# A rebuilt front of a hybrid transformer layer: x in three transfers, part of the split on GpSimd, a store of the first group ahead of the rest

### Which function is being tuned?

```python
x = L0_attn_a_x                                   # (2, 1024, 256) float32
x = x + attn_a(layernorm(x), wq, wk, wv, wo)      # 32 heads of 8, 8 key heads, rope, causal softmax
x = x + ffn(layernorm(x), w_gate_up, w_down)      # silu(gate) * up, inner size 1024
x = x + attn_b(layernorm(x), Wq, bq, Wk, ...)     # 16 heads of 16, causal softmax
x = x + ffn(layernorm(x), w_gate_up, w_down)
return x
# inside attn_a:
q = (x @ wq).reshape(B, N, H, hd); k = (x @ wk).reshape(B, N, J, hd); v = (x @ wv).reshape(B, N, J, hd)
q, k = rope(q), rope(k)                           # k and v repeated for 4 query heads each
scores = einsum('bhqd,bhkd->bhqk', q, k) / sqrt(hd)
out = einsum('bhqk,bhkd->bhqd', softmax(where(causal, scores, -inf)), v)
return out.transpose(0, 2, 1, 3).reshape(B, N, D) @ wo
```

### What does the change do?

- x comes in three transfers (tile 0, tiles 1 to 3, tiles 4 to 7) instead of two of four tiles, and statistics, factors and shifts follow the same three batches.
- The projection weights are issued ahead of the rope table.
- The eight transfers of tables and weights that are used later move from behind x to behind the load of group 0's second half.
- The store of `parts_T` is made per half of the sequence: first blocks 0 and 6 (group 0's queries and keys), then the others. The load of group 0 waits for the first alone.
- Part 2 of the split goes from VectorE to GpSimd for all tiles, and the norm of tiles 4 to 7 from ScalarE to GpSimd. GpSimd clears half of V first and the other half later, writes the rows of ones of `KT` in four pieces between the tiles, and makes its small tables for later behind attention A instead of ahead of it.
- ScalarE's and TensorE's orders in the front are changed to fit.

```diff
+IN_BATCHES = [(0, 1), (1, CHUNK), (CHUNK, TILES)]
+BATCH_OF = [b for b, (first, end) in enumerate(IN_BATCHES) for _ in range(first, end)]
+EARLY_BLOCKS = (0, HEADS_A * ROW_A // P)
...
-            for c in range(CHUNKS):
-                sp.dma_start(x[:, c * CHUNK:(c + 1) * CHUNK, :],
-                             x_rows[:, c * CHUNK:(c + 1) * CHUNK, :]).then_inc(s_x[c], 16)
-            sp.dma_start(select[:, :], select_in).then_inc(s_in.own_rows, 16)
-            sp.dma_start(mask_rows[:, :], mask_rows_in).then_inc(s_in.own_masks, 16)
-            sp.dma_start(mask_cols_f[:, :], mask_cols_in).then_inc(s_in.own_masks, 16)
-            sp.dma_start(w_out_a[:, :, :], w_out_a_in.rearrange("(k p) n -> p k n", p=P)).then_inc(s_in.wo_a, 16)
-            sp.dma_start(w_qkv_b[:, :, :], w_qkv_b_in.rearrange("(k p) n -> p k n", p=P)).then_inc(s_in.wb, 16)
-            sp.dma_start(w_out_b[:, :, :], w_out_b_in.rearrange("(k p) n -> p k n", p=P)).then_inc(s_in.wb, 16)
-            sp.dma_start(bias_v[:, :], b_qkv_b_in[2 * DIM:3 * DIM].partition_broadcast(P)).then_inc(s_in.bias, 16)
-            sp.dma_start(bias_out[:, :], b_out_b_in.partition_broadcast(P)).then_inc(s_in.bias, 16)
+            for b, (first, end) in enumerate(IN_BATCHES):
+                sp.dma_start(x[:, first:end, :], x_rows[:, first:end, :]).then_inc(s_x[b], 16)
 
             def attention_a(s, q):
 
                 rows = scratch_a.rearrange("(b p) t -> p b t", p=P)
 
-                def store(tiles):
-                    for u in range(*tiles, 2):
-                        wait(sp, q.pt_copied, u + 2)
-                        sp.dma_start(rows[:, :, u * P:(u + 2) * P],
-                                     parts_T[:, :, u * P:(u + 2) * P]).then_inc(q.stored, 16)
-                    wait(sp, q.stored, 16 * tiles[1] // 2)
+                def store_first(c):
+
+                    step = EARLY_BLOCKS[1] - EARLY_BLOCKS[0]
+                    cols = slice(c * NT, (c + 1) * NT)
+                    wait(sp, q.pt_copied, CHUNK * (c + 1))
+                    sp.dma_start(rows[:, EARLY_BLOCKS[0]:EARLY_BLOCKS[1] + 1:step, cols],
+                                 parts_T[:, EARLY_BLOCKS[0]:EARLY_BLOCKS[1] + 1:step, cols]).then_inc(q.stored_first, 16)
+
+                def store_rest(c):
+                    cols = slice(c * NT, (c + 1) * NT)
+                    for first, end in ((EARLY_BLOCKS[0] + 1, EARLY_BLOCKS[1]), (EARLY_BLOCKS[1] + 1, BLOCKS_A)):
+                        sp.dma_start(rows[:, first:end, cols], parts_T[:, first:end, cols]).then_inc(q.stored, 16)
+
+                def load_for_later():
+
+                    sp.dma_start(select[:, :], select_in).then_inc(s_in.own_rows, 16)
+                    sp.dma_start(mask_rows[:, :], mask_rows_in).then_inc(s_in.own_masks, 16)
+                    sp.dma_start(mask_cols_f[:, :], mask_cols_in).then_inc(s_in.own_masks, 16)
+                    sp.dma_start(w_out_a[:, :, :], w_out_a_in.rearrange("(k p) n -> p k n", p=P)).then_inc(s_in.wo_a, 16)
+                    sp.dma_start(w_qkv_b[:, :, :], w_qkv_b_in.rearrange("(k p) n -> p k n", p=P)).then_inc(s_in.wb, 16)
+                    sp.dma_start(w_out_b[:, :, :], w_out_b_in.rearrange("(k p) n -> p k n", p=P)).then_inc(s_in.wb, 16)
+                    sp.dma_start(bias_v[:, :], b_qkv_b_in[2 * DIM:3 * DIM].partition_broadcast(P)).then_inc(s_in.bias, 16)
+                    sp.dma_start(bias_out[:, :], b_out_b_in.partition_broadcast(P)).then_inc(s_in.bias, 16)
...
-                store((0, CHUNK))
-                sp.wait_ge(s_in.pad, 3)
+                store_first(0)
+                sp.wait_ge(q.stored_first, 16)
+                sp.wait_ge(s_in.pad, 2 + CHUNK)
                 load(0, [0])
-                store((CHUNK, TILES))
+                store_rest(0)
+                store_first(1)
+                store_rest(1)
+                sp.wait_ge(q.stored_first, 32)
                 load(0, [1])
+                load_for_later()
+                sp.wait_ge(q.stored, 16 * 2 * CHUNKS)
...
-            nc.gpsimd.memset(V[:, :, :, :], 0.0).then_inc(s_in.values_zero, 1)
+            nc.gpsimd.memset(V[:, :, 0:KV_A, :], 0.0).then_inc(s_in.values_zero, 1)
             pool.wait_ge(s_in.values_zero, 1)
             nc.gpsimd.memset(V[:, :, 0:KV_A, DA:DA + 1], 1.0).then_inc(s_in.values_one, 1)
 
             nc.gpsimd.memset(QT[:, :, :, :, :].bitcast(F32), 0.0).then_inc(s_in.pad, 1)
             nc.gpsimd.memset(KT[0:MAX_ROW, :, :].bitcast(F32), 0.0).then_inc(s_in.pad, 1)
 
+            def part2(q, u, part, heads):
+                pool.wait_ge(q.part1, u + 1)
+                nc.gpsimd.tensor_tensor(part(u)[:, :, 2, :], heads(qk_rest, u), part(u)[:, :, 1, :],
+                                        ALU.subtract).then_inc(q.parts_ready, 1)
+
+            def norm_qkv(q, t):
+
+                wait(pool, q.xn_ready, t)
+                wait(pool, q.xt_ready, t - CHUNK + 1)
+                pool.wait_ge(LN[0].ready, len(IN_BATCHES))
+                nc.gpsimd.tensor_scalar(xn[:, t % CHUNK, :], x[:, t, :], mean_var[:, t, 0:1], rstd[:, t:t + 1],
+                                        ALU.subtract, ALU.mult).then_inc(q.xn_ready, 1)
+
             pool.wait_ge(s_in.values_one, 1)
             pool.wait_ge(s_in.pad, 2)
-            nc.gpsimd.memset(KT[MAX_ROW:P, :, :].bitcast(F32), ONES_PAIR).then_inc(s_in.pad, 1)
-            pool.wait_ge(s_in.pad, 3)
+            for u in range(TILES):
+                part2(qa, u, parts_a, heads_a)
+                if u + CHUNK < TILES:
+                    norm_qkv(qa, u + CHUNK)
+                    some = slice(2 * u, 2 * u + 2)
+                    pool.wait_ge(qa.xn_ready, u + CHUNK + 1)
+                    nc.gpsimd.memset(KT[MAX_ROW:P, some, :].bitcast(F32), ONES_PAIR).then_inc(s_in.pad, 1)
+                    pool.wait_ge(s_in.pad, u + 3)
+            nc.gpsimd.memset(V[:, :, KV_A:HEADS_B, :], 0.0).then_inc(s_in.values_zero, 1)
...
+            act.dma_start(w_qkv_a[:, :, :], w_qkv_a_in.rearrange("(k p) n -> p k n", p=P)).then_inc(s_in.wa, 16)
             act.dma_start(rope_sb[:, :, :], rope.rearrange("(t p) n -> p t n", p=P)).then_inc(s_in.rope, 16)
-            act.dma_start(w_qkv_a[:, :, :], w_qkv_a_in.rearrange("(k p) n -> p k n", p=P)).then_inc(s_in.wa, 16)
...
-                wait(act, LN[0].shifted, t // CHUNK + 1)
-                wait(act, q.xt_ready, t - CHUNK + 1)
+                wait(act, LN[0].shifted, BATCH_OF[t] + 1)
                 nc.scalar.activation(xn[:, t % CHUNK, :], x[:, t, :], ACT.Identity, bias=shift[:, t:t + 1],
                                      scale=rstd[:, t:t + 1]).then_inc(q.xn_ready, 1)
 
             def qkv_a(q):
-                for t in range(CHUNK):
-                    norm_qkv(q, t)
+                norm_qkv(q, 0)
+                spread_of(LN[0], IN_BATCHES[1])
                 copy_xT(q, 0)
+                norm_qkv(q, 1)
+                norm_qkv(q, 2)
                 copy_xT(q, 1)
-                spread_of(LN[0], (CHUNK, TILES))
+                norm_qkv(q, 3)
+                part0(q, 0, parts_a, heads_a)
                 copy_xT(q, 2)
+                part1(q, 0, parts_a, heads_a)
                 copy_xT(q, 3)
-                part0(q, 0, parts_a, heads_a)
-                part1(q, 0, parts_a, heads_a)
+                spread_of(LN[0], IN_BATCHES[2])
                 for u in range(TILES):
-                    if u + CHUNK < TILES:
-                        norm_qkv(q, u + CHUNK)
                     if u + 1 < TILES:
                         part0(q, u + 1, parts_a, heads_a)
+                    if u > 0 and u - 1 + CHUNK < TILES:
+                        copy_xT(q, u - 1 + CHUNK)
+                    if u + 1 < TILES:
                         part1(q, u + 1, parts_a, heads_a)
-                    if u + CHUNK < TILES:
-                        copy_xT(q, u + CHUNK)
                     copy_parts(q, u)
...
+                wait(dve, q.parts_ready, u - 1)
                 nc.vector.tensor_tensor(heads(qk_rest, u), heads(qk, u), part(u)[:, :, 0, :],
                                         ALU.subtract).then_inc(q.rest, 1)
-
-            def part2(q, u, part, heads):
-                dve.wait_ge(q.part1, u + 1)
-                nc.vector.tensor_tensor(part(u)[:, :, 2, :], heads(qk_rest, u), part(u)[:, :, 1, :],
-                                        ALU.subtract).then_inc(q.parts_ready, 1)
...
-                for t in range(TILES):
-                    if t + 1 < TILES:
-                        project(t + 1)
-                    part2(q, t, parts_a, heads_a)
-                    if t == 0:
-                        factors(LN[0], (CHUNK, TILES))
-                        shift_of(LN[0], (CHUNK, TILES))
-                    if t + 1 < TILES:
-                        rest(q, t + 1, parts_a, heads_a)
+                stats_of_input(2)
+                project(1)
+                rest(q, 1, parts_a, heads_a)
+                factors(LN[0], IN_BATCHES[2])
```

(52 more changed lines are left out.)

### What did one profiled run look like?

The page is one execution under the profiler, slowest core; times in us unless marked ns, Lnnn a source line. Parts: engine busy times, 40 slices in busy tenths (PEclk is TensorE's granted clock), DMA queues, the critical chain, the costliest instruction groups (busy, mean ns, idle before and its releaser), DMA issues.

```text
span 501.7 us, 8705 instructions; the slowest of 8 cores (496.2 to 501.7 us)
## 1 busy us (share of the span) xinstructions
PE 439.9 (88%) x2976; PEld 241.1 (48%) x2976; DVE 347.1 (69%) x1129; ACT 265.5 (53%) x420; POOL 83.8 (17%) x113
## 2 busy tenths in 40 slices
PE   0785768899999999999999899989998996898687
PEld 0442222233333333333333246769876874555487
DVE  2676887999899999999898025463362569676433
ACT  2473414466676666767577775440555324356432
POOL 9500020032241504123230311200000000000000
PEclk9996587999999999999999999999999999799979
DMA  6324200102010020202000000000000000000000
GB/s 175 94 84 121 62 3 23 40 2 79 6 62 25 23 61 23 63 1 64 21 4 0 3 1 1 1 0 1 0 0 2 1 2 0 0 3 2 1 1 22
DMA packets 16603, 13.57 MB, mean 27 GB/s; under 512 B 3888, under 2 KB 15152, under 8 KB 16560
## 3 DMA queue, kind: packets, MB, share of 16 engines
q1 hardware_dynamic: 15248, 12.56, 8.8%
q10 hardware_dynamic: 1312, 0.46, 0.3%
HBM read 10.46 MB, written 2.36 MB: 26 GB/s over the span
## 4 chain that ended last, share of the span: by engine, by line
PE 62%; DVE 18%; issue 8%; ACT 6%; DMA 5%; SPq 1%; ACTq 0%; DVEq 0%
PE PS L1482 16%; PE PS L1389 12%; PE PS L1356 9%; PE PS L1373 9%; DVE mx L989 6%; DVE masked L983 3%; DMA w_qkv_a<-in_w_qkv_a 2%; PE PS L1397 2%; PE PS L1555 2%; PE PS L1645 1%; DVE neg_m L1008 1%; PE PS L1631 1%; PE PS L1585 1%; DVE mx_b L1159 1%; ACT work L721 1%
## 5 line engine op out<-in xcount | busy, mean ns | idle before, releaser
L721 ACT ACTIVATE work<-PS 128x1024 f32<-128x1024 f32 (+1 forms) x192 | 146.8, 811 | 84.4 <-PE PS L1373 83.2
L983 DVE CUSTOM_DVE_ANT_0 masked<-PS,mask_wide 128x128 bf16<-128x128 f32 (+3 forms) x256 | 112.8, 485 | 14.9 <-PE PS L1356 13.3
L1356 PE MATMUL PS<-KT,QT 96*128 96x512 bf16 (+3 forms) x384 | 110.8, 349 | 8.0 <-DVE mx L989 3.3
L1373 PE MATMUL PS<-QT,KT 128*128 128x512 bf16 (+3 forms) x384 | 93.6, 335 | 3.1 <-ACT work L721 1.8
L989 DVE TENSOR_REDUCE mx<-PS 128x1 f32<-128x512 f32 x128 | 83.1, 683 | 7.5 <-PE PS L1356 7.3
L1389 PE MATMUL PS<-work,V 128*32 128x512 f32 (+3 forms) x768 | 82.4, 502 | 0.6 <-POOL work L611 0.2
L611 POOL TENSOR_SCALAR_AFFINE_SELECT work<-work 128x512 f32<-128x512 f32 x64 | 40.7, 635 | 223.0 <-ACT work L721 223.0
L1356 PEld LDWEIGHTS PS<-KT,QT 96*128 96x128 bf16 x384 | 32.4, 100 | 89.1 <-DVE mx L983 39.1
L1373 PEld LDWEIGHTS PS<-QT,KT 128*128 128x128 bf16 x384 | 35.4, 100 | 31.1 <-ACT work L721 7.0
L1082 DVE TENSOR_TENSOR h_sb<-gate_sb,PS 128x512 f32<-128x512 f32 (+1 forms) x24 | 14.3, 597 | 34.8 <-ACT gate_sb L752 34.8
L752 ACT ACTIVATE gate_sb<-PS 128x512 f32<-128x512 f32 (+1 forms) x24 | 12.6, 527 | 46.9 <-PE PS L1482 46.8
(11 more groups left out here) (154 smaller groups left out, 614.7 us busy)
## 6 DMA issues: line engine op xcount, KB each, us to landing
scratch_a<-attn_mem SPq DMA_DIRECT2D x4, 512.0 KB, 3.7
w_piece<-in_w_gate_up SPq DMA_DIRECT2D x8, 256.0 KB, 2.6
QT<-scratch_a SPq DMA_DIRECT2D x16, 96.0 KB
x<-in_x SPq DMA_DIRECT2D x2, 512.0 KB, 9.4
QT<-scratch_a SPq DMA_DIRECT2D x16, 64.0 KB
w_piece<-in_w_down SPq DMA_DIRECT2D x4, 256.0 KB, 2.8
w_qkv_b<-in_w_qkv_b SPq DMA_DIRECT2D x1, 768.0 KB, 7.3
QT<-scratch_a SPq DMA_DIRECT2D x16, 32.0 KB
```

The costliest lines, as they stand in the source:

```text
L721: nc.scalar.activation(PT[:, step % 3, 2 * half:2 * half + 2, off:NT], PS[:, 2 * half:2 * half + 2, off:NT], ACT.Exp, scale=SCALE_A).then_ ...
L983: last = nc.vector.tensor_tensor_reduce(out=masked[:, (len(UNITS) * g + n) % 2, x0 * w:(x0 + 1) * w], in0=PS[:, bank, x0 * w:(x0 + 1) * w] ...
L1356: last = nc.tensor.matmul(dst, QT[0:MAX_ROW, g % 3, i // CHUNK, h, i % CHUNK * P:(i % CHUNK + 1) * P], KT[0:MAX_ROW, g, k0:k0 + w], start= ...
L1373: last = nc.tensor.matmul(PS[:, h, off:NT], KT[:, g, j * P:(j + 1) * P], QT[:, g % 3, c, h, off:NT], start=True, stop=True)
```

### What were the times without the change?

| | |
|---|---|
| time, median of 3 runs | 505.5 us (504.82 to 511.57) |
| the profiled execution | 503.73 us, span of its slowest core 501.7 us |
| spans of the 8 cores | 496.2 to 501.7 us, granted clock 0.952 to 0.962 |
| busy share of the span | PE 88%, DVE 69%, ACT 53%, POOL 17% |
| first TensorE work of the front | 13.01 us |
| first score matmul of attention A | 44.27 us |
| first transposed scores ("T") | 55.47 us |

### What was expected?

The kernel was taken as bound by TensorE in attention, the changed front by a chain of transfers, ScalarE and VectorE; 505.5 - 3.5 = 502.0 us, 8 times in 10 between 497.5 and 505.5.

### Faster or slower?

New time over old: 1.0156, so slower.

The changed kernel took 514.84 us (median of 4 runs, 513.24 to 516.74) beside 508.4 us for the kernel before in the same comparison; the ratio is 1.0156, with a 95% interval of 1.0091 to 1.0221. The changed kernel is slower by about 8 us, where 502 us and a gain of 3.5 us were forecast. The median core's span went from 500.3 to 507.9 us, so nearly all cores share the loss.

What follows compares the result with a forecast made beforehand.

Steps and rivals of the forecast that it cites:

- a front 6 us shorter: Front, up to group 0's first exponentials: projection 0 some 4 us sooner, plus some 2 us from shorter tile periods.
- The step that the queue holds the first maxima back, to about 52 us: Sync queue: first maxima wait behind rest store and late loads, about 3.1 MB; stage begins 3.5 us earlier, not 6.
- The danger case named: Late loads and rest store hold first maxima past 57 us, collide with group 1's loads; gain lost, 507 us.
- The step that the last tile is copied 6 us earlier, near 37 us: Front: sooner projection and less ScalarE work per tile bring the last tile's copy 6 us earlier, near 37 us.
- the 4 us forecast: Front's start: with w_qkv_a first and the tables gone, projection 0 at about 9 us, some 4 us sooner.
- 0.8 us forecast: Part 2 on GpSimd: 0.8 us for 320 columns, estimated from 1273 ns for 512, fitting the period.
- the 3.1 us from which the forecast wanted to take time: Tile period in the front, 3.1 us; relieving ScalarE of norm and idle gap for half the tiles gives some 2 us.
- The step that everything behind the front is unchanged: After group 0: later groups unchanged, so front savings move the kernel's end one for one.

### Why was the prediction wrong?

The forecast was 502.0 us, 3.5 us less than before, from a front 6 us shorter, of which the transfers in the sync engine's queue give back 2.5 us. Measured was a ratio of 1.0156 to the kernel before, about 8 us more than it.

**The main cause is the place of the eight late loads.** These are the transfers of tables and weights that are used later; they hold 1.8 MB and stand in the sync engine's list between group 0's load and the transfer of group 0's first maxima. In the changed kernel's slowest core the maxima are ready at 51.35 us, are issued at 55.16 us and land at 62.55 us, 7.39 us after the issue, where the kernel before needed 2.22 us; TensorE idles 9.60 us. The first exponential comes 7.6 us later (62.3 against 54.7 us, means of 8 cores). With the late loads put into a stretch near 97 us where the queue was idle and all else left as changed, the median core's span fell from 507.9 to 500.4 us, the kernel before's 500.3 us, and the ratio to 1.0055. The kernel before with these loads moved to the same place as in the change (and GpSimd's small tables made late, which alone cost nothing), its old front kept, had a ratio of 1.0200 (1.0093 to 1.0307), its median core 506.2 us.

**The step that the queue holds the first maxima back, to about 52 us, had the right mechanism and too small a size.** It put the landing 15 us behind the last tile's copy (37 to 52 us); measured are 18.9 us (43.65 to 62.55 us), of which 3.8 us pass between the copy of the maxima and their issue, behind eight issues that take 5.4 us together. The danger case named, a landing past 57 us and 507 us in all, was the one that happened, and worse. The Trainium skill, page "DMA: Bandwidth & Descriptors", section "Queues, rings and completion order", says that each queue row has its own ring on each DMA engine and that a ring's descriptors are consumed in order; by that rule the few KB of the maxima come up on a ring only after the descriptors put there ahead of them. The trace agrees: the same transfer took 7.39 us behind the loads and 2.2 us without them.

**The step that the last tile is copied 6 us earlier, near 37 us, failed, and it was the larger miss.** The copy ended at 43.0 us in the mean of 8 cores, before at 42.7 us. The start did come forward (first projection at 10.58 instead of 14.15 us on the slowest cores, 9.9 instead of 13.4 us in the mean, close to the 4 us forecast). The move of the late loads had next to no part in that: with GpSimd's parts undone the projection began at 9.7 us with these loads behind x and at 10.0 us with them in the idle stretch (means of 8 cores), and the ratios are 0.9976 and 0.9981. But the period of a tile did not shrink: from copy to copy it is 2.8 us in the mean of the eight tiles, before 2.6 us. Part 2 of the split on GpSimd was sized well (0.8 us forecast, 822 ns measured). The norm of tiles 4 to 7 was never priced on GpSimd: it takes 1302 ns on GpSimd where ScalarE needed 593 ns in the mean. Together with the 946 ns memset of `KT` rows between the tiles GpSimd has 3.07 us of work for each of the first four tiles, as much as the 3.1 us from which the forecast wanted to take time; and it can't start the first late norm before 20.68 us, since the factors it needs stand in VectorE's order behind two tiles' work. In a pair of kernels with the late loads at the end of group 1, putting the norms back on ScalarE brought the last copy 1.2 us sooner, with part 2 back on VectorE 2.2 us more, and the first exponential 3.3 us sooner in all. With the late loads in the idle stretch that undoing moved the ratio from 1.0055 to 0.9981.

The Trainium skill, page "GPSIMD Engine Reference", section "Engine selection", puts GpSimd at about twice VectorE's time for elementwise work with two inputs. The trace has 822 ns against 485 ns for the same subtraction, a factor of 1.7.

**The step that everything behind the front is unchanged failed in the last stages.** From the first exponential of one group to that of the next, groups 1 to 5 kept their 28.7 us and group 6 took 27.4 us against 27.7. But in the changed kernel and in every variant with its new front, one core in five to one in three had a mean granted clock of 0.94 or less, against one in 20 before in the executions that the ratio counts and one in 12 in all. With the late loads in the idle stretch such a core took 506.4 us where the others took 499.4 us (medians), and the slowest core sets the time. That is what remains of the loss with the late loads out of the way: the ratio of 1.0055 at a median core equal to the one before, about 3 us (about 2 us by the median times over all executions, 509.1 against 507.3 us). With GpSimd's small tables made late, alone, it was 1% of the cores (7% over all executions); with the late loads in the idle stretch and the old front 7%; with the late loads ahead of the first maxima and the old front 4 of 24, too few to tell; with the new front, GpSimd's parts undone and the loads at the start as before, 25%. So the new front brings it, but by which of its parts stays open. Whether the front's gain is lost in this way too is not settled: that last kernel's median core is 2.7 us faster than before and its slowest core not at all (503.4 us both) in the executions counted, but over all executions its median time is 505.2 us against 507.3 us. The ratio, 0.9976 (0.9941 to 1.0011), leaves both possible.

### What carries over to other kernels?

A transfer that "can wait" must be put where nothing urgent stands behind it in the same queue: look in the timeline of the issuing engine for an idle stretch, and count both the issues and the bytes (here 5.4 us of issues and 1.8 MB, which cost some 7 us in each of two critical places and nothing on the median core in the third). Ask first whether the move buys anything: here they could have stayed where they were. Before work moves to another engine, sum all that this engine will have in one period, and price each operation by itself; here the subtraction was priced and the dearer norm was not. And where the slowest of several cores sets the time, look at the median core as well, as two causes may lie on top of each other.

### What did the runs show of the hardware?

- A norm of 128x256 float32 with two per-row operands took 1302 ns on GpSimd; the same norm, in the form of a scale and a bias, took 593 ns on ScalarE.
- VectorE's addition of two SBUF operands, 128x320 float32, took 492 ns with GpSimd's parts undone, and a mean of 557 ns on the slowest core of the changed kernel (556 to 703 ns over the cores) and 662 ns with only the norms taken back from GpSimd. There, those that began at 27.86 and 30.77 us, 0.23 us behind the start of a part 2 of 0.79 us on GpSimd, took 0.91 us, and one at 17.99 us with nothing beside it 0.49 us. The Trainium skill, page "SBUF — State Buffer", section "SBUF: two separate sides", calls the interface pair that both engines share an exclusive lock when VectorE has two SBUF inputs and GpSimd reads SBUF; the traces agree in that an addition grows only where GpSimd's part 2 is in the front.
- TensorE's granted clock in the last stages differs between cores that run the same program: between 425 and 465 us it was 0.88 on one core and 0.98 on another, means over stretches at its two levels of 1.2 and 2.4 GHz. How many cores are low changed with what the kernel did some 370 us earlier, while the program of these stages was the same: over all executions 7% with the old front and the late loads in the idle stretch, 27% with the new front and these loads at the start.
